# Attention scores as 32-row matmul tiles in alternating halves of the partitions, a ring of four batches, and the maxima's transfer issued by ScalarE

### Which function is being tuned?

```python
x = x + attn(layernorm(x))      # q, k rotated; softmax(q k^T / sqrt(8)) v; then Wo
x = x + ffn(layernorm(x))       # top-2 router, rows scattered to experts,
                                # relu(rows w1 + b1) w2 + b2, gated and added back
```

### What was edited?

- A head has 32 rows of contraction instead of 96 (98 for the scores). A `QK` tile has 128 partitions: even batches have the lower 64, odd ones the upper 64, and heads 0 to 7 and 8 to 15 have 32 rows each of those. Two tiles make a ring of four batches. Row 3 and row 19 of the 32 hold the maxima.
- For every head TensorE issues score and maximum-score matmuls in turn, tile by tile; they read different groups of 32 rows.
- The maximum scores run 18 heads ahead of the scores instead of 16. x, q, k are made one step earlier, and a batch's parts are moved in three transfers of 128 partitions rather than twice three of 64. From batch 4 on a small transfer clears the rows of the maxima first.
- The maxima's transfer is issued by ScalarE right behind its copy, and the copies stand at heads 2 and 9 instead of 3 and 11 (the transposes at heads 1 and 8 instead of 4 and 10).
- The hardware loops over steps 1 to 4 and over the experts are written out.

```diff
-PART_ROWS = 96
-SCORE_ROWS = PART_ROWS + 2
+PARTS, MAX_ROW, MAX_STEP = 3, 3, 16
+LEAD = HEADS + 2
...
-        QK = [sb(f"QK{p}", [SCORE_ROWS, HEADS, 2, T], fp32r) for p in range(2)]
+        QK = [sb(f"QK{n}", [128, HALF, 2, T], fp32r) for n in range(2)]
...
+        def qk_tile(b):
+            return QK[b // 2 % 2]
+        def head_rows(b, h):
+            first = 64 * (b % 2) + 32 * (h // HALF)
+            return slice(first, first + 32)
...
-                        sp.dma_start(QK[p][n * HD:(n + 1) * HD, half * HALF:(half + 1) * HALF].bitcast(fp32),
-                                     parts[a:z, p, lo:lo + st + 1:st, :].bitcast(fp32)).then_inc(moved[half], 16)
...
-                def move_max(half, b, kb):
-                    p = kb % 2
-                    sp.wait_ge(mT_ok, 2 * b + half + 1)
-                    sp.dma_start(QK[p][PART_ROWS:SCORE_ROWS, half * HALF:(half + 1) * HALF, 0].bitcast(fp32),
-                                 mT[:, half].bitcast(fp32)).then_inc(max_in[half], 16)
...
+            def move(b):
+                p, first = b % 2, 64 * (b % 2)
+                if b < 4:
+                    sp.wait_ge(qk_set[b // 2], 2)
+                else:
+                    sp.wait_ge(score_ok, (b - 3) * HEADS)
+                    sp.dma_start(qk_tile(b)[first + MAX_ROW:first + 64:MAX_STEP, :, 0].bitcast(fp32), zeros[:]
+                                 ).then_inc(cleared[p], 16)
+                sp.wait_ge(parts_ok, b + 1)
+                for n, (lo, st) in enumerate([(0, 2), (0, 3), (1, 1)]):
+                    sp.dma_start(qk_tile(b)[first + n:first + 64:4].bitcast(fp32),
+                                 parts[:, p, lo:lo + st + 1:st, :].bitcast(fp32)).then_inc(moved[p], 16)
...
+            def scores(b, h, t):
+                q = qk_tile(b)
+                return mm(score_ps[h % 2][:, T * t:T * t + T],
+                          q[head_rows(b, h), h % HALF, 1, 128 * t:128 * t + 128],
+                          q[head_rows(b, h), h % HALF, 0, :], start=True, stop=True)
...
+            def attend(s, h):
+                b, j = divmod(s * HEADS + h + LEAD, HEADS)
...
+                for t in range(TILES):
+                    if live(s):
+                        i = scores(s, h, t)
...
+                    if live(b):
+                        i = max_scores(b, j, t)
...
+            def copy_max(half, b):
+                act.wait_ge(mT_ps, 2 * b + half + 1)
+                atleast(act, max_in[half], 16 * b)
+                fn(mT[:, half], psB[0:2 * HALF, 0:T], ACT.Copy).then_inc(mT_ok, 1)
+                first = head_rows(b, half * HALF).start
+                act.wait_ge(mT_ok, 2 * b + half + 1)
+                act.dma_start(qk_tile(b)[first + MAX_ROW:first + 32:MAX_STEP, :, 0].bitcast(fp32),
+                              mT[:, half].bitcast(fp32)).then_inc(max_in[half], 16)
```

More of the change, by code:

```diff
@@ L195, in build @@
         dve_chain, pool_chain = sem("dve_chain"), sem("pool_chain")
[L196 to L246, removed]
@@ L271, in split_rope, with live @@
[L271 to L275, removed]
-            ops.tensor_tensor(rope[:], rot1[:], rot2[:], ALU.add).then_inc(rope_ok, 1)
[L278 to L284, removed]
+        def live(b):
+            return 0 <= b < BATCHES
@@ new lines, in qk_tile, with max_bank, out_bank, at @@
+        def qk_tile(b):
[3 more added lines that the diff above has]
+            return slice(first, first + 32)
+        def max_bank(g):
+            return max_ps[g % 3]
+        def out_bank(s):
+            return bank[5] if s == BATCHES else psC
+        def at(s, head, last):
+            return last if s == BATCHES else head
+        def atleast(engine, semaphore, value):
+            if value > 0:
+                engine.wait_ge(semaphore, value)
@@ L347, in early @@
+            for s in STEPS:
+                if live(s - 1):
                     sp.wait_ge(xbias_ok, s)
                     sp.dma_start(xres[:], x_rows(s - 1)).then_inc(tail_dma, 16)
[L349 to L364, removed]
+                if live(s + 2):
+                    if s == 0:
+                        sp.wait_ge(zeros_set, 1)
+                    move(s + 2)
+                if 1 <= s + 4 < BATCHES:
+                    atleast(sp, xn1_ok, s + 3)
+                    sp.dma_start(xin[:, s % 2], x_rows(s + 4)).then_inc(x_in[s % 2], 16)
+                if live(s - 1):
@@ L383, in _ @@
                 load_rows(e, e)
-            def refill(e, j):
+            for e in range(EXPERTS - 2):
+                j = e % 2
                 sp.wait_ge(w1p_ok, e + 1)
@@ L394, in refill @@
                 load_expert(e + 2, j)
-            with sp.Fori(0, (EXPERTS - 2) // 2) as i:
-                for j in range(2):
-                    refill(2 * i + j, j)
             sp.wait_ge(added, 16 * SLOT_TILES * EXPERTS)
@@ new lines, in x_transpose, with project @@
+            def x_transpose(b):
+                pe.wait_ge(xn1_ok, b + 1)
+                if live(b - 2):
+                    pe.wait_ge(mT_ok, 2 * (b - 2) + 1)
+                elif b:
+                    pe.wait_ge(qs_ev, b)
+                for t in range(TILES):
+                    i = tr(psB[:, 128 * t:128 * t + 128], xn1[:, b % 2, t], ident)
+                i.then_inc(xT_ps, 1)
+            def project(b, cols, done):
+                for n, c in enumerate(cols):
+                    i = mm(psB[:, T * n:T * n + T], W[:, c:c + 128], xT[:, b % 2], start=True, stop=True)
+                i.then_inc(done, 1)
@@ new lines, in project_v, with max_transpose @@
+            def project_v(b):
+                if b:
+                    pe.wait_ge(mT_ok, 2 * b)
+                else:
+                    pe.wait_ge(qs_ev, 2)
+                for t in range(TILES):
+                    i = mm(psB[:, 128 * t:128 * t + 128], xT[:, b % 2, 128 * t:128 * t + 128],
+                           W[:, W_V:W_V + 128], start=True, stop=True)
+                i.then_inc(v_ps, 1)
+            def max_transpose(half, b):
+                pe.wait_ge(mparts_ok, 2 * b + half + 1)
+                if half:
+                    pe.wait_ge(mT_ok, 2 * b + 1)
+                    pe.wait_ge(qs_ev, min(b + 3, BATCHES))
+                else:
+                    pe.wait_ge(v_ok, b + 1)
+                for t in range(TILES):
+                    i = tr(psB[0:2 * HALF, 128 * t:128 * t + 128],
+                           mparts[:, half, t].rearrange("p a h -> p (a h)").bitcast(fp32), ident)
+                i.then_inc(mT_ps, 1)
@@ new lines, in attend, with values @@
+                for t in range(TILES):
+                    if live(s):
+                        i = scores(s, h, t)
+                        if t == TILES - 1:
+                            i.then_inc(score_ok, 1)
+                    if live(b):
+                        i = max_scores(b, j, t)
+                        if t == TILES - 1:
+                            i.then_inc(max_ps_ok, 1)
+            def values(b, n):
+                grp, pos = n // 2, n % 2
+                pe.wait_ge(prob_ok, b * HEADS + 4 * n + 4)
+                if n == 0:
+                    pe.wait_ge(v_ok, b + 1)
+                    atleast(pe, O_ok, b)
+                for t in range(TILES):
+                    c = V_BASE[2 * t + pos] + 128 * grp
+                    for j in range(4):
+                        i = mm(pv_ps[32 * j:32 * j + 32, T * grp:T * grp + T],
+                               VA[:, b % 2, c + 32 * j:c + 32 * j + 32],
+                               P[:, (4 * n + j) % 8, T * t:T * t + T],
+                               start=(pos == 0 and t == 0), stop=(pos == 1 and t == 1))
+                i.then_inc(pv_ok, 1)
@@ new lines, in o_transpose, with on_transpose @@
+            def o_transpose(s):
+                pe.wait_ge(O_ok, s)
+                if s < BATCHES:
+                    pe.wait_ge(hit_ok, s)
+                for t in range(TILES):
+                    for g in range(2):
+                        i = tr(out_bank(s)[:, 256 * t + 128 * g:256 * t + 128 * g + 128],
+                               O[:, g, 128 * t:128 * t + 128], ident)
+                i.then_inc(Otr_ok, 1)
+            def on_transpose(s):
+                pe.wait_ge(On_ok, s)
+                for t in range(TILES):
+                    i = tr(out_bank(s)[:, 128 * t:128 * t + 128], On[:, t], ident)
+                i.then_inc(OT_ps, 1)
@@ new lines, in project_out, with xn2_transpose @@
+            def project_out(s):
+                pe.wait_ge(OT_ok, s)
+                pe.wait_ge(xbias_ok, s + 1)
+                for t in range(TILES):
+                    y = out_bank(s)[:, 128 * t:128 * t + 128]
+                    mm(y, OT[:, 128 * t:128 * t + 128], W[:, W_O:W_O + D], start=True, stop=False)
+                    i = mm(y, ident, xbias[:, t], start=False, stop=True)
+                i.then_inc(y_ok, 1)
+            def xn2_transpose(s):
+                pe.wait_ge(xn2_ok, s)
+                for t in range(TILES):
```

(241 more changed lines are left out.)

675 lines of the change are left out of this document (168 added, 507 removed).

### What does the profiler show before the change?

One profiled execution on the slowest core, in us unless ns is written; L12 is line 12 of the kernel. 1 busy time (PEld: TensorE's weight loads), 2 busy tenths in 40 slices (PEclk: granted clock), 3 DMA queues, 4 the chain that ended last, 5 costly groups with the idle time before them and its releaser, 6 DMA issues.

```text
span 320.1 us, 5603 instructions
## 1 busy us (share of the span) xinstructions
PE 218.7 (68%) x1706; PEld 179.2 (56%) x1706; DVE 175.2 (55%) x487; ACT 124.1 (39%) x266; POOL 138.8 (43%) x195
## 2 busy tenths in 40 slices
PE   0604739949969969969889699984209986687100
PEld 0303528737849848858678488653108976577100
DVE  6264835826836947959689577514404864443100
ACT  2010014635645655666576466873102322211000
POOL 8540410511420760753626506262640645665663
PEclk9999956978966996999999969999557999989755
DMA  4535152261350361361541721620031666662232
GB/s 150 202 56 70 12 68 34 45 78 27 53 89 2 56 116 19 59 111 31 98 68 26 120 28 48 173 64 16 6 76 34 147 129 120 121 119 29 24 26 23
DMA packets 28648, 22.20 MB, mean 69 GB/s; under 512 B 3559, under 2 KB 25533, under 8 KB 28628
## 3 DMA queue, kind: packets, MB, share of 16 engines
q1 hardware_dynamic: 23700, 16.98, 27.8%
q0 software_dynamic: 4928, 4.97, 9.0%
HBM read 9.31 MB, written 6.55 MB: 50 GB/s over the span
## 4 chain that ended last, share of the span: by engine, by line
PE 43%; DMA 25%; issue 10%; POOL 8%; DVE 6%; ACT 3%; POOLq 1%; SPq 1%; ACTq 0%; DVEq 0%
DMA QK<-mT 14%; PE bank L463 10%; PE bank L476 9%; DMA out<-yg,token 8%; PE bank L452 7%; PE bank L426 6%; POOL out L1083 5%; DMA QK<-parts 2%; DVE rot L822 1%; ACT P L643 1%; PE bank L490 1%; DVE bv_rep L773 1%; PE bank L512 1%; POOL QK L978 1%; SPq L331 1%
## 5 line engine op out<-in xcount | busy, mean ns | idle before, releaser
L790 DVE TENSOR_REDUCE negmax<-bank 128x2 f32<-128x512 f32 x128 | 84.4, 684 | 38.9 <-PE bank L452 38.2
L643 ACT ACTIVATE P<-bank 128x512 f32<-128x512 f32 x128 | 73.7, 593 | 53.3 <-PE bank L463 52.6
L463 PE MATMUL bank<-QK 98*128 98x256 f32 x256 | 66.5, 346 | 23.1 <-DMA QK<-mT 22.7
L452 PE MATMUL bank<-QK 96*128 96x256 f32 x256 | 57.7, 316 | 12.0 <-DMA QK<-parts 11.9
L463 PEld LDWEIGHTS bank<-QK 98*128 98x128 f32 x256 | 44.5, 212 | 37.8 <-DMA QK<-mT 18.6
L452 PEld LDWEIGHTS bank<-QK 96*128 96x128 f32 x256 | 45.6, 220 | 13.9 <-DMA QK<-parts 12.6
L1083 POOL DMA_INDIRECT out<-yg,token x24 | 38.5, 1606 | 21.0 <-DVE yg L959 9.8
L1019 POOL DMA_INDIRECT rows<-pay,dest x32 | 32.0, 1000 | 13.5 <-issue 12.1
L476 PE MATMUL bank<-P,VA 128*32 128x256 f32 x512 | 36.2, 402 | 0.9 <-ACT P L643 0.9
L276 POOL TENSOR_TENSOR rope<-rot 128x512 f32<-128x512 f32 x7 | 8.9, 1275 | 61.5 <-DVE rot L822 61.5
L616 PE MATMUL bank<-w2s,hT 128*128 128x128 f32 x192 | 24.6, 287 | 1.6 <-DVE hT L937 1.6
(11 more groups left out here) (110 smaller groups left out, 338.7 us busy)
## 6 DMA issues: line engine op xcount, KB each, us to landing
QK<-parts SPq DMA_DIRECT2D x48, 128.0 KB
w1s<-w SPq DMA_DIRECT2D x8, 256.0 KB, 3.5
w2s<-w SPq DMA_DIRECT2D x8, 256.0 KB, 2.6
rows<-blank POOLq DMA_DIRECT2D x2, 780.0 KB, 5.2
xe<-rows SPq DMA_DIRECT2D x8, 195.0 KB, 2.6
xin<-x SPq DMA_DIRECT2D x8, 128.0 KB, 2.2
xres<-x SPq DMA_DIRECT2D x8, 128.0 KB, 5.5
out<-x SPq DMA_DIRECT2D x8, 128.0 KB, 3.9
```

Of the source, the lines that this page charges most:

```text
L452: i = mm(max_bank(p, h)[:, T * t:T * t + T], QK[1 - p][0:PART_ROWS, h, 0, 128 * t:128 * t + 128], QK[1 - p][0:PART_ROWS, h, 1, :], start=T ...
L463: i = mm(score_ps[h % 2][:, T * t:T * t + T], QK[p][0:SCORE_ROWS, h, 1, 128 * t:128 * t + 128], QK[p][0:SCORE_ROWS, h, 0, :], start=True, ...
L643: fn(P[:, h % 8], score_ps[h % 2][:], ACT.Exp, scale=float(HD) ** -0.5).then_inc(prob_ok, 1)
L790: V.tensor_reduce(negmax[:, h // HALF, :, h % HALF], max_bank(p, h)[:].rearrange("p (t k) -> p t k", t=TILES), axis=AX.X, op=ALU.max, nega ...
```

### How fast was the old version?

| | |
|---|---|
| median of 3 executions | 321.24 us (320.42 to 321.99) |
| span of the profiled execution (the page gives no other time for it) | 320.1 us |
| first score matmul starts, last one starts | 48.3 us, 214.4 us |
| TensorE busy, of the span | 218.7 us, 68% |
| VectorE busy | 175.2 us, 55% |
| ScalarE busy | 124.1 us, 39% |
| GpSimd busy | 138.8 us, 43% |
| mean granted TensorE clock, of full speed | 0.861 |

### What was expected?

TensorE bounds attention at about 20.8 us a step, then VectorE at 16.5 us. Eight steps save 34 us, an earlier second score stage perhaps 3 us: 321 - 37 = 284 us, likeliest 286 us, range 270 to 318 us.

### Did it help?

New time over old: 1.136, so slower.

The changed kernel takes 364.18 us (median of 4 executions, 361.16 to 366.29) against 321.57 us before (also 4 executions), a ratio of 1.136 with a 95% interval of 1.128 to 1.143. The profiled execution spans 361.8 us. From the first score matmul to the end of the last one it takes 206.8 us (49.4 to 256.2) where the kernel before took 166.5 us (48.3 to 214.7). What follows is the same, 105.6 us against 105.4 us, so the loss is in the eight steps of attention.

The account below looks back on a forecast made before the run.

Parts of the forecast that it names:

- The clock: TensorE in attention: fed 32 rows, the granted clock may stay at 1.2 GHz, kernel about 350 us; any slower outcome 0.17.
- a partly low one: TensorE's granted clock in attention: if only partly low, the kernel takes about 305 us; no separate chance given.
- some 14 us a step: TensorE's need per attention step after overlap and the shorter transfer wait, less than VectorE's about 15.3 us.
- The overlap: Score and maximum-score matmuls of a head, in different row groups, overlap: about 0.24 us a head, 3.8 us a step.
- The transfer's wait: Scores waiting for the maxima's transfer in attention: most of 22.7 us removed, about 2.8 us a step.
- VectorE as the new limit: Attention steps: VectorE, not TensorE, becomes the limit; 16.5 us a step expected, eight steps saving 34 us.
- The expert part and the written-out loops: After attention: the expert part's 105 us stays, and written-out loops move it little.
- The second score stage: Start of attention's second score stage: comes earlier, saving perhaps 3 us more.
- the 37 us of the forecast's sum: Total saving forecast for the kernel, subtracted from 321 us to give 284 us.

### Why was the prediction wrong?

The kernel was forecast to go from 321 to 286 us and went to 364 us. The main cause is TensorE's clock: with 32 rows of contraction in place of 96 to 98, and with the maxima's transfer issued by ScalarE, 318 of the 512 score and maximum-score matmuls ran at the pace of 1.2 GHz, where 94 had before. Cutting rows that held only zeros, in the kernel before and nothing else, took it from 320 to 420.9 us with every score matmul at 1.2 GHz. Giving the changed kernel tiles of 64 rows, half of them adding zero, took it from 364 to 331.2 us.

- **The clock, the step that failed.** The forecast named a low clock as the strongest way to slower, priced it at 350 us (a partly low one at 305 us), and gave all slower outcomes 17%. Its sum rested on TensorE's needing some 14 us a step, which kept the pace of the matmuls before and gave no reason why the clock would hold with a third of the rows. TensorE was busy about 23.1 us a step instead (206.8 less 21.8 us idle, in eight steps). A busy TensorE was not enough to hold the clock: from 192 to 240 us it was busy 44.5 of 48 us and stayed at 1.2 GHz, and the kernel with the rows cut was idle 0.3 us in 263.3 us and stayed there too. What to test first was in the code: 72 of 96 rows were zeros that the result does not need. The low clock is paid by every matmul, not by the scores alone. In the attention stage the score matmuls took 73.4 us of TensorE's time, as before (73.3), because the overlap made up for the clock; the same value matmuls took 16.1 us more and the other matmuls 20.2 us more. That is 36.3 of the 40.3 us by which the stage grew.
- **The overlap, right in kind and too large in size.** A score and a maximum-score tile do run at the same time. Expected was 0.24 us a head, half of 0.48 us. At the high clock a head took 0.31 us for its first pair and 0.12 us for the second, 0.43 us together, whenever another kind of matmul came before it, which saves 0.05 us; the full saving came only in the second of two heads that followed each other. The weights of a narrow tile were loaded after the other matmul, not while it ran: their load starts only 0.07 us before that matmul's end. In the kernel before, with 96 and 98 rows, it starts as late behind value matmuls, but 0.27 us ahead of the end of the other matmuls at the high clock, and behind those only 2 of 61 score matmuls were slow in this way, against all 50 after. The Trainium skill, page "TensorE: Matmul & The Clock Gate", Part 3, says that a weight load overlaps with running matmuls only where its group of rows differs; the 0.51 us against 0.21 us behind a matmul of 128 rows agrees with it, but the 0.24 us of the 96-row matmuls behind those of 128 rows does not, and the measurement decides.
- **The transfer's wait, gone as forecast, but the time did not come back.** The 22.7 us in which the scores waited for the maxima fell to none. But the forecast spread all of it over the eight steps, and 5.8 us lay ahead of the first; 16.9 us, some 2.1 us a step and not 2.8, were there to be saved. TensorE's idle time in the stage still was 21.8 us, against 17.9 us: 7.3 us waiting for ScalarE's copy in front of the router, 6.6 us for VectorE's rotation between the projections, and smaller ones. Issuing the transfer holds ScalarE for 0.62 us, sixteen times, in front of copies that TensorE needs, and the forecast left that out. With 64-row tiles, putting the issue back on SyncE brought 331.2 down to 318.0 us; with 32-row tiles, 364.2 down to 338.3 us. So it is the second cause, and most of its effect with 32 rows again goes through the clock: 318 matmuls at the pace of 1.2 GHz became 242, and idle time gave only 4.1 of the 25.0 us by which the stage shrank. In the changed kernel it weighs about as much as the rows: with the issue back on SyncE alone the executions scatter from 329.5 to 348.2 us, and the fastest gains as much as the 64-row tiles did. How the issue lowers the clock stays open. The Trainium skill, page "DMA: Bandwidth & Descriptors", section "Issuing engines are not separate DMA queues", says that another issuing engine saves only the sequencer's time of issue; here that time was moved onto a busier engine, and the transfer was no more in time than from SyncE.
- **VectorE as the new limit** was never reached: it was busy 12 to 16 us of 24 us through the middle of the stage, at steps of about 26 us.
- **The expert part and the written-out loops** did as forecast as far as the time behind the last score matmul shows, 105.6 us against 105.4 us; no run tests the written-out steps of attention alone. The second score stage did not start earlier, 49.4 us against 48.3 us, where 3 us had been hoped for: the 5.8 us wait in front of it was gone, but from 20 us on TensorE was busy 20.5 us before it started, against 11.9 us.
- **What the rest of the change is worth.** At 64 rows in both, the kernel before took 349.1 us in its profiled execution and the changed kernel with SyncE's issue 318.0 us. So overlap, ring, longer lead and earlier copies together were worth about 31 us; the rows given up, and the issue on ScalarE, took back more. That this is near the 37 us of the forecast's sum is partly luck: in the stage the score matmuls took 29.9 us less by overlap and clock together, all other matmuls 16.0 us less, and the idle time, which the forecast wanted to remove, was 10.3 us longer.

### What carries over to other kernels?

Rows of zeros in a matmul can be what keeps TensorE at 2.4 GHz: before a contraction is packed into fewer rows, cut the rows alone in the old kernel and look at the pace of all its matmuls. Small tiles saved most here where many of one kind followed each other; between full-height matmuls, each change to them exposed a weight load. Give a transfer's issue to the engine with idle time, and count the issue as work of that engine.

### What did the runs show of the hardware?

- A matmul's rows of zeros count for the granted clock: 96 and 98, 62 and 64, 30 and 32 rows, otherwise one kernel, gave 94, 164 and 512 of 512 score and maximum-score matmuls at the pace of 1.2 GHz, with TensorE idle 17.9, 7.1 and 0.3 us in the stage. The kernel with the least idle time had the lowest clock.
- The granted clock in the profile reads full speed until its first record, at 316.9 us with 30 and 32 rows, although every score matmul before that went at 1.2 GHz. The pace of known matmuls tells the level: 0.41 us where 0.28 us is the high one.
- Behind matmuls of 128 rows, a score matmul of 30 to 64 rows waited for its weight load, some 0.19 us at 2.4 GHz (0.31 against 0.12 us) and 0.30 us at 1.2 GHz (0.51 against 0.21 us); one of 96 or 98 rows did so behind the value matmuls, and behind other 128-row matmuls in only 2 of 61 cases.
